# First three tiles of an audio tower: finer waits for the Exps, another order of the stages, and three copies and loads that change place

### What does this kernel compute?

```python
def tower(x):                                   # x (32, 256, 64)
    h = max_pool(x, window=2, stride=1)         # along the frames, SAME
    h = conv_3_taps(h, blur)                    # depthwise, [2, 4, 2] / 8
    h = max_pool(h, window=2, stride=2)         # h (32, 128, 64)
    n = layernorm(h)
    q, k, v = n @ Wq + bq, n @ Wk + bk, n @ Wv + bv
    h = h + softmax(causal(q @ k.T / 8)) @ v
    n = layernorm(h) * gamma + beta             # tokens, 64
    w = softmax_of_top_2(n @ Wr + br)           # 8 weights, 6 of them 0
    y = 0
    for e in range(8):                          # every expert for every token
        y += (gelu(n @ W1[e] + b1[e]) @ W2[e] + b2[e]) * w[e]
    return h + y
```

### What does the change do?

- `smallest` raises its semaphore after each batch, in the order in which the Exps take them, and each Exp waits for its own batch alone. The other waits on that semaphore count batches.
- The stage of the second tile's attention comes ahead of the first tile's logits and up projections. For this `turn_x2(0)` waits for the copy of the second tile's turned Exps, and the attention of tile 1 waits for the residual of tile 0.
- The blur of the last group moves behind the first up projections of tile 1. What was step 3 is now written out by hand, and the steps start with k = 4.
- A Gelu of one column stands behind `take_x2(0)`, ahead of the first real one.
- The copy of v for tiles 0 and 2 moves from VectorE to ScalarE. The second half of the W1 products moves behind `score(0)` on TensorE, and its copy behind `take_x1(1)` on ScalarE.

```diff
...
 exp_warm = sb("exp_warm", [P, 1])
+gelu_warm = sb("gelu_warm", [P, 1])
 one = sb("one", [P, 1])
...
     def exps(t):
-        act.wait_ge(least_ready, t + 1)
         if t >= 1:
             act.wait_ge(probs_turned, t)
-        for j in TURN:
+        for n, j in enumerate(TURN):
+            act.wait_ge(least_ready, J * t + n + 1)
             nc.scalar.activation(probs[:, j], masked[:, j], ACT.Exp, bias=least[t % 2][:, j:j + 1],
...
     take_u(0)
+    take_v(0)
     take_w1(0)
-    take_w1(1)
     exps(0)
...
     take_x1(1)
+    take_w1(1)
     take_u(1)
...
     exps(1)
+    take_probs(1)
     take_x2(0)
-    take_probs(1)
+
+    nc.scalar.activation(gelu_warm[:], minus_half[:, 0:1], ACT.Gelu)
     gelu(0, 0)
     gelu(0, 1)
-    share_gap(0)
-    take_x1(2)
     gelu(0, 2)
     gelu(0, 3)
-    take_u(2)
+    take_x1(2)
     gelu(0, 4)
     gelu(0, 5)
+    take_u(2)
+    take_v(2)
+    take_x2(1)
+    share_gap(0)
     gelu(0, 6)
     gelu(0, 7)
-    for k in range(3, TILES):
+    exps(2)
+    take_x1(3)
+    take_probs(2)
+    gelu(1, 0)
+    gelu(1, 1)
+    share_gap(1)
+    take_u(3)
+    for e in range(2, E):
+        gelu(1, e)
+    for k in range(4, TILES):
         step(k)
...
             dve.wait_ge(probs_ready, J * p)
-        for j in range(J):
-            last = V.tensor_tensor_reduce(out=masked[:, j], in0=scores[:, j // 2, (j % 2) * T:(j % 2 + 1) * T], in1=mask[:],
-                                          scale=1.0, scalar=BEYOND, op0=ALU.add, op1=ALU.min,
-                                          accum_out=least[p % 2][:, j:j + 1])
-        last.then_inc(least_ready, 1)
+        for j in TURN:
+            V.tensor_tensor_reduce(out=masked[:, j], in0=scores[:, j // 2, (j % 2) * T:(j % 2 + 1) * T], in1=mask[:],
+                                   scale=1.0, scalar=BEYOND, op0=ALU.add, op1=ALU.min,
+                                   accum_out=least[p % 2][:, j:j + 1]).then_inc(least_ready, 1)
...
         choose(r)
-        if d > 0:
-            combine(d, 0)
+        combine(d, 0)
         take_v(p)
...
         moments_2(t)
-        if d == 0:
-            combine(d, 0)
         combine(d, 1)
...
-    take_v(0)
     pool_pairs(2)
     smallest(0)
+    take_w1_rest(0)
     take_even(2)
     pool_pairs(3)
-    take_w1_rest(0)
     residual(0)
     moments_2(0)
-    pool_z(2)
     smallest(1)
...
     take_w1_rest(1)
-    pool_pairs(4)
+    pool_z(2)
     moments_1(2)
     variance_1(2)
-    take_even(3)
     dve.wait_ge(b1_part_ready, 1)
...
     V.tensor_tensor(b1_f[:], b1_sum[:], w1_cols_sb[:, E * C:E * C + E], ALU.add).then_inc(b1_ready, 1)
+    residual(1)
+    moments_2(1)
+    take_even(3)
+    pool_z(3)
+    scale_2(1)
+    moments_1(3)
+    variance_1(3)
     rank(0)
     choose(0)
-    residual(1)
-    moments_2(1)
-    pool_z(3)
     weigh(0)
-    scale_2(1)
+    pool_pairs(4)
     take_w(0)
-    take_v(2)
-    moments_1(3)
-    variance_1(3)
+    smallest(2)
+    rank(1)
     take_even(4)
-    smallest(2)
     pool_z(4)
-    for k in range(3, TILES):
+    choose(1)
+    moments_1(4)
+    variance_1(4)
+    take_v(3)
+    residual(2)
+    weigh(1)
+    moments_2(2)
+    combine(0, 0)
+    combine(0, 1)
+    take_w(1)
+    scale_2(2)
+    combine(0, 2)
+    combine(0, 3)
+    smallest(3)
+    for k in range(4, TILES):
         step(k)
...
+    def centre_w1(half):
+        pe.wait_ge(w1_in, 16)
+        pe.wait_ge(h_ready, 1)
+        rows_of = slice(half * C, (half + 1) * C)
+        MM(hidden[half][:], centre_g[rows_of], w1_sb[rows_of], start=True, stop=True).then_inc(w1_centred, 1)
+
     def up(r, e):
...
         if d == LAST and q >= 2:
-            pe.wait_ge(least_ready, TILES)
+            pe.wait_ge(least_ready, J * TILES)
             pe.wait_ge(v_ready, TILES)
...
         pe.wait_ge(split2_ready, t + 1)
-        pe.wait_ge(probs_t_ready, t + 1)
+        pe.wait_ge(probs_t_ready, max(t + 1, 2))
+        if t == 1:
+            pe.wait_ge(x2t_ready, 1)
         if t == LAST - 1:
             pe.wait_ge(o_ready, LAST - 3)
-        if t >= 1:
+        if t >= 2:
             pe.wait_ge(w_t_ready, t)
...
         if p >= 1:
-            pe.wait_ge(least_ready, p)
+            pe.wait_ge(least_ready, J * p)
         for i in range(2):
...
     def turn_probs(t):
-        if t >= 1:
+        if t == 1:
+            pe.wait_ge(probs_t_ready, 1)
+        if t >= 2:
             pe.wait_ge(x2t_ready, t)
+        if t == 2:
+            pe.wait_ge(w_t_ready, 1)
         for n, j in enumerate(TURN):
...
             pe.wait_ge(bias_ready, 1)
+        elif t == 1:
+            pe.wait_ge(h2_ready, 1)
         else:
...
         pe.wait_ge(x2t_ready, r + 1)
-        pe.wait_ge(h2_ready, r + 1)
+        pe.wait_ge(h2_ready, max(r + 1, 2))
+        if r == 1:
+            pe.wait_ge(lg_ready, 1)
         if r == LAST:
...
             pe.wait_ge(x2t_ready, TILES)
+        elif r == 0:
+            pe.wait_ge(x2t_ready, 2)
         else:
...
         p, t, r, d, o = k, k - 1, k - 2, k - 3, k - 4
-
-        if d > 0:
-            down(d, 0)
-            down(d, 1)
+        down(d, 0)
+        down(d, 1)
         logits(r)
...
         attend(t)
-        if d == 0:
-            down(d, 0)
-            down(d, 1)
-        else:
-            down(d, 2)
+        down(d, 2)
         up(r, 2)
...
         up(r, 5)
-        if d == 0:
-            down(d, 2)
         down(d, 3)
...
     project(0)
-    pe.wait_ge(w1_in, 16)
-    pe.wait_ge(h_ready, 1)
-    for half in range(2):
-        rows_of = slice(half * C, (half + 1) * C)
-        MM(hidden[half][:], centre_g[rows_of], w1_sb[rows_of], start=True, stop=True).then_inc(w1_centred, 1)
+    centre_w1(0)
     score(0)
+    centre_w1(1)
     blur_even(2)
...
     attend(0)
+    project(1)
     blur_odd_rest(2)
-    project(1)
+    score(1)
     blur_even(3)
-    score(1)
-    blur_odd_first(3)
+    turn_probs(1)
     turn_x2(0)
-    blur_odd_rest(3)
-    logits(0)
+    attend(1)
     up(0, 0)
     up(0, 1)
-    turn_probs(1)
-    attend(1)
-    turn_x1(2)
+    blur_odd(3)
+    logits(0)
     up(0, 2)
     up(0, 3)
-    project(2)
-    blur_even(4)
-    turn_w(0)
+    turn_x1(2)
     up(0, 4)
     up(0, 5)
-    score(2)
+    project(2)
+    turn_x2(1)
     up(0, 6)
     up(0, 7)
-    turn_x2(1)
-    blur_odd(4)
-    for k in range(3, TILES):
+    score(2)
+    logits(1)
+    up(1, 0)
+    turn_w(0)
+    up(1, 1)
+    blur_even(4)
+    blur_odd_first(4)
+    turn_x1(3)
+    turn_probs(2)
+    blur_odd_rest(4)
+    project(3)
+    attend(2)
+    down(0, 0)
+    down(0, 1)
+    up(1, 2)
+    up(1, 3)
+    score(3)
+    turn_w(1)
+    up(1, 4)
+    up(1, 5)
+    down(0, 2)
+    down(0, 3)
+    up(1, 6)
+    up(1, 7)
+    turn_x2(2)
+    for k in range(4, TILES):
         step(k)
...
```

### Where does the old version spend its time?

One profiled execution on the slowest core, in us unless ns is written; L12 is line 12 of the kernel. 1 busy time (PEld: TensorE's weight loads), 2 busy tenths in 40 slices (PEclk: granted clock), 3 DMA queues, 4 the chain that ended last, 5 costly groups with the idle time before them and its releaser, 6 DMA issues.

```text
span 137.5 us, 2550 instructions
## 1 busy us (share of the span) xinstructions
PE 127.6 (93%) x664; PEld 75.6 (55%) x664; DVE 106.4 (77%) x534; ACT 86.4 (63%) x157; POOL 56.6 (41%) x64
## 2 busy tenths in 40 slices
PE   6997999668799999999999999999999899979992
PEld 2474555246467554774486559545754555433462
DVE  3279888999968789598889979994987678674581
ACT  4012462539569775987898599779977895816300
POOL 3002632050263339522980595256027305443770
PEclk9999999999999999999999999999999999999998
DMA  3999600000038003810571094118204900865702
GB/s 72 331 207 396 247 5 0 0 5 0 0 114 198 2 10 114 191 38 5 156 159 38 5 217 88 41 35 232 48 1 118 226 6 12 200 148 161 182 5 76
DMA packets 9166, 14.05 MB, mean 102 GB/s; under 512 B 960, under 2 KB 3520, under 8 KB 9152
## 3 DMA queue, kind: packets, MB, share of 16 engines
q1 hardware_dynamic: 8432, 13.12, 35.5%
q10 hardware_dynamic: 720, 0.77, 2.3%
HBM read 12.70 MB, written 1.18 MB: 101 GB/s over the span
## 4 chain that ended last, share of the span: by engine, by line
PE 68%; issue 3%; DVE 3%; POOL 1%; ACT 1%; DVEq 0%; POOLq 0%
PE expert L916 20%; PE hidden L902 12%; PE hidden L903 9%; PE mixed L975 4%; PE scores L955 3%; PE mixed L987 3%; PE turned L928 2%; PE turned L963 2%; PE scores L943 2%; PE scores L945 2%; PE turned L1010 1%; PE scores L916 1%; PE mixed L1010 1%; PE turned L999 1%; PE scores L936 1%
## 5 line engine op out<-in xcount | busy, mean ns | idle before, releaser
L481 ACT ACTIVATE g_sb<-hidden,b_f 128x512 f32<-128x512 f32 x64 | 40.6, 685 | 19.1 <-PE hidden L903 19.0
L916 PE MATMUL expert<-g_sb,w_b 128*64 128x512 f32 x120 | 30.4, 610 | 0.5 <-DVE yw L704 0.5
L902 PE MATMUL hidden<-x2t,w_hi 128*128 128x512 f32 x64 | 29.0, 454 | 0.6 <-ACT g_sb L481 0.4
L903 PE MATMUL hidden<-x2t,w_lo 128*128 128x512 f32 x64 | 25.2, 394 | 0.0
L704 DVE SCALAR_TENSOR_TENSOR yw<-expert,w_b,w_bc 128x512 f32<-128x512 f32 x30 | 22.0, 747 | 3.8 <-PE expert L916 3.5
L357 POOL TENSOR_TENSOR rstd<-ve,minus_half 128x4 f32<-128x4 f32 x8 | 8.1, 1010 | 33.4 <-DVE ve L643 33.4
L902 PEld LDWEIGHTS hidden<-x2t,w_hi 128*128 128x128 f32 x64 | 12.1, 189 | 14.9 <-issue 13.7
L375 POOL TENSOR_TENSOR y<-yw 128x512 f32<-128x512 f32 x8 | 10.3, 1287 | 10.2 <-DVE split L654 8.3
L337 POOL TENSOR_TENSOR rstd<-ve,minus_half 128x4 f32<-128x4 f32 x8 | 8.1, 1014 | 11.2 <-DVE ve L602 11.2
L903 PEld LDWEIGHTS hidden<-x2t,w_lo 128*128 128x128 f32 x64 | 12.1, 190 | 0.8
L916 PEld LDWEIGHTS expert<-g_sb,w_b 128*64 128x64 f32 x120 | 6.8, 135 | 10.3 <-issue 7.1
(11 more groups left out here) (143 smaller groups left out, 222.3 us busy)
## 6 DMA issues: line engine op xcount, KB each, us to landing
w_bc<-w_dram SPq DMA_DIRECT2D x30, 256.0 KB, 4.7
x_sb<-in_x SPq DMA_DIRECT2D x3, 768.0 KB, 7.7
out<-h_all SPq DMA_DIRECT2D x7, 128.0 KB, 1.9
x_sb<-in_x SPq DMA_DIRECT2D x2, 384.0 KB, 5.0
w_bc<-w_dram ACTq DMA_DIRECT2D x2, 256.0 KB, 5.1
w_cols_sb<-in_w_cols SPq DMA_DIRECT2D x1, 260.0 KB, 9.8
w_b<-in_w SPq DMA_DIRECT2D x1, 258.0 KB, 9.5
w_sb<-in_w SPq DMA_DIRECT2D x1, 256.0 KB, 6.2
```

The lines of the kernel that those rows point to most:

```text
L481: nc.scalar.activation(g_sb[r % 2][e][:], hidden[e % 2][:], ACT.Gelu, bias=b1_f[:, e:e + 1]).then_inc(g_ready, 1)
L902: MM(hidden[e % 2][:], w1_hi[:, e], x2t[r % 2][:], start=True, stop=False)
L903: MM(hidden[e % 2][:], w1_lo[:, e], x2t[r % 2][:], start=False, stop=True).then_inc(hidden_done, 1)
L916: last = MM(pair_bank(d, q)[half * C:(half + 1) * C], w2_sb[:, 2 * q + half], g_sb[d % 2][2 * q + half][:], start=True, stop=True)
```

### What were the times without the change?

| what | value |
|---|---|
| median time of 3 executions | 139.11 us |
| time of the profiled execution | 139.29 us |
| span of the profiled execution | 137.5 us |
| TensorE (PE) busy | 127.6 us, 93% |
| VectorE (DVE) busy | 106.4 us, 77% |
| ScalarE (ACT) busy | 86.4 us, 63% |
| GpSimd (POOL) busy | 56.6 us, 41% |
| table loads at the Gelu line | 7, 9.0 us |
| table loads at the Exp line | 6, 7.7 us |
| mean granted TensorE clock | 0.996 of full speed |

### What was predicted before the run?

The prediction took TensorE as the bound, with 3.7 us idle in the hand-ordered stretch. Savings of 1.30 + 0.4 + 0.7 + half of 1.10, about 3.0, less 0.9 of new waits, gave 2.1 us: 137.0 us, range 136.0 to 138.4.

### What happened to the run time?

Faster: a run takes 1.0% less time than it did.

The changed kernel takes 137.8 us (median of 6 executions, 137.53 to 138.28) against 139.15 us of the kernel before beside it. The ratio of the means is 0.9898, 95% interval 0.9872 to 0.9924, so the change makes the kernel faster, by 1.35 us or 1%. The profiled execution has a span of 136.1 us, against 137.5.

The account below looks back on a forecast made before the run.

Parts of the forecast that it names:

- half of 1.10 us: First norm's result reaches TensorE 1.10 us late; Exps by batch and v's copy on ScalarE were to save half.
- other gaps: TensorE's remaining idle time in the hand-ordered stretch, counted as 0.7 us of savings without naming places.
- The change takes the wait for the logits away wholly, 1.30 us: Second attention waits 1.30 us until VectorE has read the logits; waiting for tile 0's residual instead removes all of it.
- the wait for the copy: In the new order the turned norm stands behind the copy of the Exps, about 0.7 us idle.
- Exps by batch, priced together with the copy of v at half of 1.10 us: Ahead of the first norm, the first Exp starts about 0.6 us sooner, twice over, shrinking the 1.10 us wait.
- v on ScalarE, 0.4 us off VectorE's queue: Ahead of the first norm, copying v on ScalarE takes 0.4 us off VectorE's queue.
- The early table load, 0.4 us and more: At the first Gelu, early load and biases let Gelus start near 27.3 us, saving TensorE 0.4 us directly, more behind.
- New waits, 0.9 us, VectorE without slack: VectorE, busy 23.7 of 27.6 us, has almost no slack; the new order's own waits cost some 0.9 us.
- the first weights: They come late in VectorE's queue in the new order, named among its new waits without a size of their own.
- All of TensorE's work stays, so what is saved there moves the end by as much: From 14 to 41.6 us, cutting TensorE's 3.7 us of idle time moves the end by the same amount.

### Why the prediction came out right, and which of its steps did not

The forecast was 137.0 us with a range of 136.0 to 138.4, and 137.8 us was measured. The direction and the stretch were right: the gain lies wholly ahead of the first down projection, and the steps behind it ran as before. From the first projection to the first down projection, each in its own trace, the changed kernel takes 30.46 us and the kernel before 31.98. This distance is called the stretch below.

The reason given for most of the gain was not right. The prediction added up some 3.0 us of savings, less 0.9 of new waits. Of the 3.0 us, 1.30 stood on a step that paid nothing, and the parts that paid were in it with half of 1.10 us and at most 0.7 us of "other gaps" that it doesn't name. That the time fell into the range is in part luck.

**The main cause** is not the order of stages but two of its three small parts: each Exp waiting for its own batch's minimum, and v of two tiles copied by ScalarE. The third part is the early Gelu. Taken off the changed kernel one after the other, one trace for each kernel:

| kernel | stretch, us | step |
|---|---|---|
| changed | 30.46 | |
| changed, Exps wait for all four minima | 31.31 | +0.85 |
| that, v of two tiles back on VectorE, and no early Gelu | 31.85 | +0.54 |
| that, with the old order (the kernel before) | 31.98 | +0.13 |

The times agree: the new order alone measures 1.0012 of the kernel before (0.9977 to 1.0048), the small parts alone in the old order 0.9877 (0.9843 to 0.9911), both together 0.9898 (0.9872 to 0.9924). Exps by batch alone in the old order were not run, nor was the early Gelu.

**"The change takes the wait for the logits away wholly, 1.30 us": this step failed.** The wait left the trace and the time did not, since with the order alone nothing is gained. The new order puts the turned norm of tile 0 behind the turned Exps of tile 1, in the same bank, and the last blur's second half behind the turned Exps of tile 2. With the order alone TensorE then waits 0.56 and 0.69 us for these Exps and 0.78 us for the copy of the first ones. The prediction saw the wait for the copy and priced it at 0.7. It didn't see that the Exps of tile 1, ready 2.7 us ahead of TensorE in the old order (26.28 us, turned from 28.98 on), have nothing to spare in the new one.

**Exps by batch, priced together with the copy of v at half of 1.10 us: right mechanism, too small.** Undone in the changed kernel they cost 0.85 us by the trace. The time goes from 0.9898 to 0.9959 of the kernel before, which is less clear: in executions at a granted clock of 0.996 or more it is 138.34 against 137.8 us, 0.5 us. They pay 0.23 us at the first tile, 0.62 at the second and 0.60 at the third, and 0.60 of that is taken up again ahead of the last blur, which waits for VectorE. At the first tile they pay in the old order as well: its four turned Exps took 1.21 us before and 0.60 with the small parts alone.

**v on ScalarE, 0.4 us off VectorE's queue: the queue was right, the larger place was missed.** In the old order the scores of tile 2 waited 0.69 us for VectorE's copy of v. That wait stood in the trace before, and the sum has it at most among its unnamed gaps. The copy alone, moved in the old order, gained 0.77 us by the trace, and the ratio is 0.9934 (0.9911 to 0.9957). In the new order no such wait stands, and what is left is VectorE's queue: with v back on it and no early Gelu, its pooling for the last blur starts 38.08 - 14.02 = 24.06 us behind the first projection instead of 36.76 - 13.24 = 23.52, 0.54 us later, and the stretch is 0.54 us longer.

**The early table load, 0.4 us and more: wrong in the new order.** Without it the changed kernel takes 137.92 us and its stretch 30.44 us, the same. With it the first Gelu starts at 28.62 us and not near 27.3, since the load ends only at 28.45 and VectorE's sum of the biases at 28.53. The load itself takes 1.28 us wherever it stands, and the Trainium skill, page "ScalarE: Activation LUTs", section "What ACT_TABLE_LOAD costs", gives about 1283 ns for it. In this stretch the slowest queue is VectorE's, busy for 93% of the time from 24 to 38 us up to the pooling that the last blur waits for, so a Gelu that is 1.3 us later delays nothing further on. In the old order it may pay a little: ahead of the third up projection TensorE waits 0.26 us with the small parts, against 0.43 before.

**New waits, 0.9 us, VectorE without slack: right.** TensorE waits 0.78 us for the copy of the turned Exps and 0.30 for VectorE's pooling of the last group; no idle time is put down to the first weights, which the prediction named. A further reduction of 0.68 us on VectorE made the stretch 0.58 us longer in its trace, though the time shows only 0.3 us, which is not clear of the noise.

**"All of TensorE's work stays, so what is saved there moves the end by as much": wrong.** In the stretch TensorE's idle time fell from 3.71 to 1.32 us, and the stretch became only 1.52 us shorter, because TensorE is busy for 29.14 us of it instead of 28.27. The matmuls are the same, but they don't take the same time. The four products that centre W1 ran two at a time before and were busy for 1.1 us; split around the scores they take 2.1 us. The turned Exps add 0.3 us (2.5 to 2.8), as four that each wait for their own Exp spread from 0.60 over 1.11 us without showing idle time. What the split costs the end was not measured by undoing it alone. Most of it seems to lie where TensorE would wait anyhow: the attention of the first tile starts 5.80 us behind the first projection, against 5.67 with the small parts in the old order, where the products stand together.

### What carries over to other kernels?

When a wait is reordered away, ask which producer the engine meets next and whether that one has slack: here the wait for the logits became one for the Exps, and the new order is worth no more than the old one, neither without the small parts (1.0012 of the kernel before) nor with them (0.9898 against 0.9877). Give every wait of the stretch a place of its own in the sum, the short ones too. Measure what is saved from start to start of two fixed instructions, not from idle or busy time: matmuls that ran side by side can come apart when the order changes. Try the small parts alone before a large reordering: here they gave the whole gain.

### What was not expected of the hardware?

TensorE's granted clock can fall inside this stretch. With the small parts in the old order, one profiled execution had it at 0.50 of full speed from 33 to 35 us, the 1.2 GHz level, after TensorE had been busy for 1.69 us of the 3 us from 28 to 31. The pieces that take 2.32 us at full clock took 3.89 there, and that execution 139.18 us instead of the median 137.92. The kernel before had as much idle time at that place in its own trace (busy for 1.70 us of the same 3) and kept 1.00, so what decides it stays open.

It is not rare either. Beside the experiments the kernel before ran 28 times. In 12 of these its mean granted clock was 0.988, as in that trace, and they took 139.53 to 140.07 us; the other 16 took 138.92 to 139.56. None of the six executions of the changed kernel had it. So the medians hold a little of the clock: where it stayed at 0.995 or more, the kernel before has a median of 139.08 us (16 executions), the changed one 137.8, and the gain is 1.3 us. The order alone has 139.34 there (8 executions).

VectorE and GpSimd got in each other's way when the copy of v left VectorE. The pooling of a group, which takes 1.22 us by itself, then starts at once and takes 1.67, and GpSimd's power of 128x4 goes from 1.02 to 2.00 us. GpSimd's next operation starts 0.94 us later with it (16.97 against 16.03 us), so that the next tile's turn on TensorE waits 0.39 us for it. These are the two timelines of the kernel with the copy of v alone, VectorE and then GpSimd, and then both of the kernel before:

```profile
14.28 1.67 DVE L571 TENSOR_TENSOR y_all<-x_sb 128x1024 f32<-128x1024 f32 x1
...
14.25 0.62 POOL L343 TENSOR_TENSOR centred<-h_all,mom 128x256 f32<-128x256 f32 x1 [3.06 <-DVE mom L597]
14.83 2.00 POOL L337 TENSOR_TENSOR rstd<-ve,minus_half 128x4 f32<-128x4 f32 x1
...
15.10 1.22 DVE L569 TENSOR_TENSOR y_all<-x_sb 128x1024 f32<-128x1024 f32 x1
...
14.86 1.02 POOL L337 TENSOR_TENSOR rstd<-ve,minus_half 128x4 f32<-128x4 f32 x1
```

The Trainium skill, page "SBUF — State Buffer", section "SBUF: two separate sides", says that VectorE, where its operation has two inputs in SBUF and GpSimd's reads SBUF, and GpSimd take one pair of ports as an exclusive lock, whichever starts first holding it for its whole instruction. The pooling is such an operation. With the copy of v alone the trace agrees: GpSimd's subtraction (14.25 to 14.87 us) started first and the pooling took 0.45 us longer, and the pooling's end (15.95 us) lies 0.88 us ahead of the power's. In the kernel before, the power started first (14.86 us) and the pooling 0.24 us later, and neither was longer than alone, 1.02 and 1.22 us, which a lock held for the whole instruction would not give. There the measurement decides: a power of 128x4 did not hold the pooling up.
